# Two of sixteen state adds per chunk moved from VectorE to TensorE in a fused macaron block with a selective-scan mixer

## The diff under test

ADDED lists, for each block, the units whose fourth state VectorE still adds: the last two of the block, except units 2 and 18. For these two TensorE sums both states of the hp pair, as it does in the first two groups of a block. VectorE adds 14 states per chunk, and the counts for which it waits on its own adds follow the list.

```diff
+        ADDED = [[n for n in (NG * b + NG - 2, NG * b + NG - 1) if n not in (2, 18)] for b in range(ND)]
...
                 dve.wait_ge(s_r, NU * c + NG * (b + 1))
-                for n in (NG * b + NG - 2, NG * b + NG - 1):
+                for k, n in enumerate(ADDED[b]):
                     V.tensor_tensor(y, y, hp[:, n % NH, SG - SD - 1, :], ALU.add).then_inc(s_ya, 1)
-                    dve.wait_ge(s_ya, 2 * (ND * c + b) + n % 2 + 1)
+                    dve.wait_ge(s_ya, sum(len(a) for a in ADDED) * c + sum(len(a) for a in ADDED[:b]) + k + 1)
...
                 pe.wait_ge(s_pr, NU * c + (n + 1))
-                last = 1 if g >= NG - 2 else 0
+                last = 1 if n in ADDED[b] else 0
                 for k in range(SG - SD - last):
                     ins = M.matmul(y_sum(b), ident[:, :], hp[:, n % NH, k, :],
                                    start=False, stop=(g == NG - 1), skip_group_check=True)
```

## What the kernel has to compute

```python
x = x + 0.5 * ffn(layernorm(x), W_r, W_k, W_v, mu_r, mu_k)      # x: (4, 2048, 512) float32
x = x + mixer(layernorm(x), W_in, conv_w, conv_b, W_x, W_dt, b_dt, W_out, A, D)
x = x + 0.5 * ffn(layernorm(x), W_r, W_k, W_v, mu_r, mu_k)

def mixer(inp, W_in, conv_w, conv_b, W_x, W_dt, b_dt, W_out, A, D):   # 1024 channels, 16 states
    x, z = split((inp - mean(inp)) @ W_in)
    x = silu(depthwise_conv4(x, conv_w) + conv_b)
    Bm, Cm = split(x @ W_x)
    delta = softplus(x @ W_dt + b_dt)
    # per token t:  h = exp(delta_t * A) * h + delta_t * B_t * u_t ;  y_t = sum over 16 states of h * C_t
    y = selective_scan(x, delta, Bm, Cm, A)
    y = (y + x * D) * silu(z)
    return y @ W_out + inp
```

## Baseline

| | |
|---|---|
| median of 3 runs | 5300.96 us (5300.76 to 5301.46) |
| the profiled execution | 5301.37 us, its span 5299.6 us |
| TensorE matmuls busy | 5149.5 us, 97% |
| VectorE busy | 4797.7 us, 91% |
| GpSimd busy | 4033.1 us, 76% |
| ScalarE busy | 3822.1 us, 72% |
| granted TensorE clock, mean | 0.993 |

### One profiled run, no edit

The page is one execution under the profiler, slowest core; times in us unless marked ns, Lnnn a source line. Parts: engine busy times, 40 slices in busy tenths (PEclk is TensorE's granted clock), DMA queues, the critical chain, the costliest instruction groups (busy, mean ns, idle before and its releaser), DMA issues. The chain is left out here.

```text
span 5299.6 us, 78283 instructions
## 1 busy us (share of the span) xinstructions
PE 5149.5 (97%) x22400; PEld 4133.8 (78%) x22400; DVE 4797.7 (91%) x8052; ACT 3822.1 (72%) x9596; POOL 4033.1 (76%) x1700
## 2 busy tenths in 40 slices
PE   8999989999999999999999999999999999979999
PEld 6777767778777877778777878777777778758887
DVE  6777679999999999999999999999999999966775
ACT  4656568878877888787778878877888887744443
POOL 1111069999999999999999999999999999931110
PEclk9999999999999999999999999999999999989999
DMA  2222231111111111111111111111111111111111
GB/s 82 89 78 82 97 108 45 45 45 53 56 54 48 45 45 45 45 45 45 49 50 49 45 47 55 54 55 45 45 45 45 45 45 45 65 52 56 63 51 45
DMA packets 137340, 291.31 MB, mean 55 GB/s; under 512 B 23280, under 2 KB 40688, under 8 KB 136944
## 3 DMA queue, kind: packets, MB, share of 16 engines
q1 hardware_dynamic: 136944, 286.75, 16.2%
HBM read 218.53 MB, written 68.18 MB: 54 GB/s over the span
## 5 line engine op out<-in xcount | busy, mean ns | idle before, releaser
L948 POOL TENSOR_TENSOR mx_dbu<-mx_bs,mx_du 128x2048 f32<-128x2048 f32 x512 | 2320.1, 4531 | 101.8 <-DVE mx_hp L1231 74.7
L1145 ACT ACTIVATE mx_ps_da<-mx_dl,mx_a 128x256 f32<-128x256 f32 x4096 | 1776.0, 465 | 58.3 <-DVE mx_hp L1231 23.8
L1231 DVE TENSOR_TENSOR_SCAN mx_hp<-mx_ps_da,mx_hst,mx_dbu 128x256 f32<-128x256 f32 x2048 | 1503.1, 734 | 11.1 <-ACT mx_ps_da L1145 8.1
L1231 DVE TENSOR_TENSOR_SCAN mx_ps_da<-mx_ps_da,mx_hst,mx_dbu 128x256 f32<-128x256 f32 x2048 | 1416.9, 738 | 16.3 <-POOL mx_dbu L948 6.9
L961 POOL TENSOR_TENSOR mx_hp<-mx_hp,mx_cs 128x1024 f32<-128x1024 f32 (+1 forms) x576 | 1218.1, 2120 | 2.7 <-ACT mx_hst L1075 2.7
L1384 PE MATMUL mx_ps_y<-mx_hc,mx_ident 128*128 128x256 f32 x4096 | 1054.7, 380 | 2.9 <-ACT mx_ps_y L1014 2.8
L1351 PE MATMUL mx_ps_m<-mx_u,mx_w_dt 128*128 128x256 f32 x4096 | 925.9, 379 | 1.3 <-issue 1.3
L1384 PEld LDWEIGHTS mx_ps_y<-mx_hc,mx_ident 128*128 128x128 f32 x4096 | 779.6, 190 | 111.4 <-ACT mx_ps_y L1014 4.5
L1351 PEld LDWEIGHTS mx_ps_m<-mx_u,mx_w_dt 128*128 128x128 f32 x4096 | 778.1, 190 | 107.5 <-issue 1.7
L1394 PE MATMUL mx_ps_y<-mx_hp,mx_ident 128*128 128x256 f32 x3072 | 837.0, 381 | 15.6 <-POOL mx_hp L961 15.6
L1394 PEld LDWEIGHTS mx_ps_y<-mx_hp,mx_ident 128*128 128x128 f32 x3072 | 580.5, 190 | 183.0 <-issue 88.1
(11 more groups left out here) (120 smaller groups left out, 7005.5 us busy)
## 6 DMA issues: line engine op xcount, KB each, us to landing
mx_bs<-bc_scratch SPq DMA_DIRECT2D x128, 512.0 KB, 4.6
mx_cs<-bc_scratch SPq DMA_DIRECT2D x128, 512.0 KB, 3.8
mx_hT<-hT_scratch SPq DMA_DIRECT2D x32, 518.0 KB, 4.1
hT_scratch<-f_h2T SPq DMA_DIRECT2D x16, 1024.0 KB, 8.5
mx_xo<-xs_scratch SPq DMA_DIRECT2D x32, 512.0 KB, 3.6
x_scratch<-mx_xo SPq DMA_DIRECT2D x32, 512.0 KB, 2.9
f_x<-in_L_attn_inp SPq DMA_DIRECT2D x12, 1024.0 KB, 6.4
xs_scratch<-f_x SPq DMA_DIRECT2D x12, 1024.0 KB, 4.4
```

Of the source, the lines that this page charges most:

```text
L948: G.tensor_tensor(dbu[:, n % NM:n % NM + 2].rearrange("p n s t -> p (n s) t"), bs[:, g:g + 2].rearrange("p n s t -> p (n s) t"), bcast(du[ ...
L1145: ins = A.activation(ps_da[DA_BANK[p]][:, k, :], dl[:, b % NL, :], ACT.Exp, scale=a_sb[:, b, s:s + 1])
L1231: ins = V.tensor_tensor_scan(da if half == 0 else hp[:, n % NH, k, :], da, dbu[:, n % NM, s, :], hst[:, b, SG * g + s:SG * g + s + 1], ALU ...
```

## Timing with the edit

About level: a run takes 0.33% less time than it did.

The changed kernel takes 5283.82 us (median of 7 runs, 5280.67 to 5286.23) against 5300.96 us before; the ratio is 0.9967, 95% interval 0.9957 to 0.9978. That is 17.1 us faster, where 15.5 were forecast.

A forecast was written before the change was run, and what follows sets the result against it. VectorE was taken to bound, except at step 24, where it waits for ScalarE, itself held by TensorE. Savings of 14.1, 0.3, 0.9 and 0.2 us made 15.5, so 5300.96 became 5285.5 us, range 5272 to 5295.

The forecast's parts named there:

- The loop that closes a chunk: Chain through VectorE, TensorE and ScalarE said to set the chunk's length, 123.9 us; other work counts only beyond its slack.
- The product, 0.43 us,: Each of two identity products added on TensorE per chunk, two records each, was put at 0.43 us.
- the add: Each of two VectorE adds removed per chunk, in steps 9 and 25, was taken as 0.44 us saved.
- The second dependence: VectorE's product with C in step 23 reuses the hc sums' buffer: slack 0.46 to 0.03 us, 0.01 us of wait.
- TensorE's slack: Waits at gate products, 0.42 us in step 1 and 0.57 in steps 5, 9, 13, absorb state 2's product by step 13.
- Behind step 25: TensorE runs 0.44 us later against VectorE; step 28's slack falls from 0.72 to 0.28 us and the delay ends there.
- rival B: TensorE's lateness meets ScalarE in steps 28, 0 or 4; 9 us comes back, 5294.8 us; chance 20%.
- The sum: Over all chunks, 14.1 us from state 2, 0.3 and 0.9 from state 18, 0.2 from chunk 0: 15.5 us.
- Rival A: Both adds on VectorE are saved whole, state 18's product being hidden: 28.2 us, 5272.8 us; chance 12%.
- Rival C: Register work exposed in VectorE's queue inside the loop: one operation per block gives 5297.0 us, three 5320.1; chance 6%.

The follow-up runs named there:

- state 10: Only state 10 is moved to TensorE's sums, against the kernel before the change: 5311.50 us against 5301.08, ratio 1.0019.
- state 18: Only state 18 is moved to TensorE's sums, against the kernel before the change: 5300.01 us against 5301.08, ratio 0.9996.
- state 2: Only state 2 is moved to TensorE's sums, against the kernel before the change: 5285.60 us against 5301.08, ratio 0.9969.
- 2 and 26: States 2 and 26 are moved to TensorE's sums, against the kernel before the change: 5270.76 us against 5300.49, ratio 0.9944.
- states 2 and 19: States 2 and 19 are moved to TensorE's sums, against the kernel before the change: 5278.21 us against 5301.08; again, 5276.98 against 5300.49.
- with sixteen: TensorE sums every state and VectorE adds none, against the kernel before the change: 5433.24 us against 5300.92, ratio 1.0250.
- with three: States 2, 19 and 30 are moved to TensorE's sums, against the kernel before the change: 5275.21 us against 5300.92, ratio 0.9952.

## Looking back

### Why the prediction came out

**The loop that closes a chunk** was right: taps of step 12, TensorE's steps 13 to 23, the tap and da, step 24, VectorE up to step 12. Four edits of one list test it, by the length of chunk 12: a product inside this part of TensorE's with the add inside VectorE's shadow costs 0.43 us (state 10), a product inside with the add outside is worth 0.03 (state 18), both outside is worth 0.47 (state 2), and two of these 0.95 (2 and 26). The prediction's reading that VectorE waits for nobody but ScalarE's da left out two small things: 5.5 us in three waits at the start of a sequence (L1259, for ScalarE) and 0.4 us for GpSimd. Neither lies in this loop.

**The product, 0.43 us,** was right to the hundredth; **the add** was mis-sized: 0.47 us and not 0.44. It measured 0.47 us in step 9 and in step 25. What goes with a removed add isn't half of the 0.91 us but the longer of the two distances; the one that stays is 0.44 us to the gating product.

**The second dependence** (the product with C of step 23) was put at 0.01 us and is 0.09. The prediction gave a release 0.04 us; here it takes 0.11, from 2286.06 + 1.03 = 2287.09 to 2287.20. That it costs nothing was right, since step 24 waits that much less: 1.99 us and not the 2.1 I gave.

**TensorE's slack.** It catches up by step 13 as said, with 0.10 us left where 0.13 was worked out (and 0.14 in step 9, as worked out). Step 5 has only 0.28 us left where my sum gives 0.57 - 0.02 = 0.55: the 0.42 us of step 1 in chunk 12 is not the rule; in chunks 10, 13 and 14 of the kernel before it is 0.08. The pause in step 29 of chunk 11 had given TensorE 0.33 us there. It changed nothing, because step 5 had room.

**Behind step 25** nothing is given back (rival B): in step 28 the third scan follows the first by 1.28 us as before (2304.08 to 2305.36), though the tap there waits 0.93 us instead of 0.46. With states 2 and 19, where VectorE comes earlier, this place does cost 0.07 us.

**The sum,** by the profiled spans (5299.6 and 5282.1, 17.5 us): 29 chunks of 0.52 us, 15.1; chunks 0, 30 and 31 1.4; what is left, 2.8, are pauses in VectorE's program, 1.6 in the first and 1.2 in the second pass of the loop, which the new program doesn't have there; outside the scans 1.8 us the other way (the first scan starts at 719.4 us instead of 718.1, and 0.6 us at the other end), which differs as much between two profiles of the kernel before (716.9). The forecast missed the pauses, which no step of it had, and had 0.03 us per add too little. The pauses are also why the mean chunk fell by 0.62 us and not by 0.52, out of the forecast 123.4 to 123.5 us. That the time lands within 1.6 us is in part luck, since the last term offsets them.

**Rival A** needed TensorE's idle 1.2% to be where the product goes. But a removed add comes back whole only where the product stands outside the loop (state 26 for 18). The judgement by weight loads, which gives TensorE a fifth to spare, is not borne out: with sixteen TensorE paces the chunk, at 2935.21 us of weight loads in 3592.5, 82%, and with three it is held 0.03 us in chunk 12, at 2793.23 in 3444.9, 81%. The stretch with three products:

```profile
1042.50:4487.40 3444.90, 3440.22 (x14953) 2793.23 (x14952) 3388.30 (x5744) 2783.61 (x7561) 3376.34 (x1401) 1.00 0.15 48
```

**Rival C**: in chunk 12, inside the loop, the gating product starts 0.44 us behind the one add, so no register operation has come into view there. Step 1 of chunk 9, which showed one before, shows the same after, 0.99 us for two adds:

```profile
1834.86 0.87 DVE L1211 TENSOR_TENSOR mx_ps_y<-mx_ps_y,mx_hp 128x256 f32<-128x256 f32 x2
1835.85 0.42 DVE L1218 TENSOR_TENSOR mx_gy<-mx_ps_y,mx_gy 128x256 f32<-128x256 f32 x1
```

### What to carry to other kernels

When two engines are both 98% busy, the busy share doesn't say what moving work between them is worth; find the loop of waits that closes one period, and ask for each end of the move whether it lies on it. Work may be added to an engine in the stretch before it would wait anyway, and is worth removing only where the other engine doesn't run into a wait afterwards; one moved add was worth 0.47, 0.03 or -0.43 us a chunk here, by its index alone. A third engine can stand close behind: the third add was given back to ScalarE. And behind a product that somebody needs is a better place than ahead of it, until the next one in the queue is needed too (19 against 18, and 26 against 19).

### What the runs showed of the hardware

- Pauses of 0.2 to 0.4 us between two VectorE instructions, with nothing between them in the trace but register operations and waits, stand at the same instructions in two profiles of one program and at others when 36 waits are added ahead. Those that the change took away came to 2.8 us in the two passes of the loop, part of what it gained. That they are fetches of the program was not shown.
- A float32 gate product of eight records takes 1.89 us when TensorE comes to it busy and 2.00 us when it was held, even for 0.03 us (step 13 with three states). To the start of the next product these are 1.73 and 1.83 us.
- A wait disappears from the list of waits before it is gone: TensorE is held 0.10 us in step 13 of the changed kernel's chunk 12, and the list has 10 waits in 28 chunks.
- Each of ScalarE's two ACT_TABLE_LOADs around a silu took 1.28 us (step 5 with three states).
